# The last two up slots written out, down weights begun sooner, three h buffers, two code buffers, four x1 rows

**Trace summary.** The page is one execution under the profiler, slowest core; times in us unless marked ns, Lnnn a source line. Parts: engine busy times, 40 slices in busy tenths (PEclk is TensorE's granted clock), DMA queues, the critical chain, the costliest instruction groups (busy, mean ns, idle before and its releaser), DMA issues.

```text
span 1790.3 us, 20240 instructions
## 1 busy us (share of the span) xinstructions
PE 1650.9 (92%) x7840; PEld 789.2 (44%) x7840; DVE 1260.6 (70%) x1620; ACT 1031.7 (58%) x1116; POOL 68.7 (4%) x98
## 2 busy tenths in 40 slices
PE   6874689999999999999999999996799999999987
PEld 6762334444444444444444444442334444444433
DVE  7887656767668577676676766848469875867677
ACT  5745467676767676776766776775579661610000
POOL 3152100000000000000000000000000000000000
PEclk9997899999999999999999999998899999999999
DMA  6230023233223242332323322433544444434365
GB/s 255 79 155 33 1 88 112 89 112 130 103 98 130 71 153 88 112 130 70 131 96 104 139 102 89 144 109 111 194 172 158 180 178 154 164 118 148 101 245 210
DMA packets 76848, 226.40 MB, mean 126 GB/s; under 512 B 5200, under 2 KB 19920, under 8 KB 76240
## 3 DMA queue, kind: packets, MB, share of 16 engines
q1 hardware_dynamic: 76752, 225.10, 35.3%
HBM read 156.93 MB, written 68.16 MB: 126 GB/s over the span
## 4 chain that ended last, share of the span: by engine, by line
PE 75%; DVE 13%; DMA 4%; ACT 4%; issue 3%; SPq 0%; POOL 0%; DVEq 0%; ACTq 0%; POOLq 0%
PE ps L1379 18%; PE ps L1380 18%; PE ps L1381 18%; PE ps L1494 6%; PE ps L1496 6%; PE ps L1495 6%; ACT codes L599 2%; DVE xa L1231 1%; DMA out_dram<-xb 1%; DVE tmp L917 1%; DVE xb L1231 1%; DVE stats L845 1%; PE ps L1348 1%; DMA xb<-x_dram 1%; DMA codes<-q_dram 1%
## 5 line engine op out<-in xcount | busy, mean ns | idle before, releaser
L599 ACT ACTIVATE codes<-codes 128x1024 f32<-128x1024 f32 (+1 forms) x576 | 606.7, 1054 | 68.6 <-DMA codes<-q_dram 57.0
L1231 DVE SCALAR_TENSOR_TENSOR xb<-ps,y_back,xb 128x512 f32<-128x512 f32 x175 | 129.8, 749 | 77.3 <-PE ps L1496 72.5
L1379 PE MATMUL ps<-xa,wg 128*128 128x512 f16 x392 | 150.1, 383 | 23.5 <-DVE xa L1039 19.9
L1379 PE MATMUL ps<-xb,rw 128*128 128x512 f16 x392 | 150.5, 384 | 14.6 <-DVE rw L1076 5.8
L1379 PE MATMUL ps<-xb,wg 128*128 128x512 f16 x392 | 149.6, 382 | 9.8 <-DVE rw L1055 9.8
L1381 PE MATMUL ps<-xb,rw 128*128 128x512 f16 x392 | 150.3, 383 | 0.0
L1380 PE MATMUL ps<-xb,rw 128*128 128x512 f16 x392 | 150.2, 383 | 0.0
L1380 PE MATMUL ps<-xa,wg 128*128 128x512 f16 x392 | 150.1, 383 | 0.0
L1381 PE MATMUL ps<-xa,wg 128*128 128x512 f16 x392 | 150.0, 383 | 0.0
L1379 PE MATMUL ps<-xa,rw 128*128 128x512 f16 x392 | 149.8, 382 | 0.0
L1380 PE MATMUL ps<-xa,rw 128*128 128x512 f16 x392 | 149.8, 382 | 0.0
(11 more groups left out here) (230 smaller groups left out, 2893.3 us busy)
## 6 DMA issues: line engine op xcount, KB each, us to landing
codes<-q_dram SPq DMA_DIRECT2D x72, 512.0 KB, 4.6
absm<-a_dram SPq DMA_DIRECT2D x69, 512.0 KB, 3.7
h_dram<-rw SPq DMA_DIRECT2D x28, 1024.0 KB, 4.2
h_dram<-rw SPq DMA_DIRECT2D x28, 768.0 KB, 4.7
gs<-h_dram SPq DMA_DIRECT2D x24, 896.0 KB, 4.8
gs<-h_dram SPq DMA_DIRECT2D x16, 1344.0 KB, 5.9
xa<-h_dram SPq DMA_DIRECT2D x8, 896.0 KB, 4.7
xa<-a_dram SPq DMA_DIRECT2D x13, 512.0 KB, 5.1
```

Of the source, the lines that this page charges most:

```text
L599: fn(real, real if step else whole, ACT.Prelu, bias=at0, scale=slope, alpha=left).then_inc(bends_done, 1)
L1231: return v.scalar_tensor_tensor(out=dst, in0=ps[:, bank, :], scalar=y_back[:, 0:1], in1=dst, op0=ALU.mult, op1=ALU.add)
L1379: mm(dst, w_hi, x_hi, start=(start and kt == 0), stop=False, skip_group_check=True)
```

**Old kernel.**

| | us |
|---|---|
| median of 3 runs | 1790.79 (1790.76 to 1796.33) |
| the profiled execution | 1792.07 |
| its span | 1790.3 |
| TensorE busy | 1650.9 (92%) |
| VectorE busy | 1260.6 (70%) |
| ScalarE busy | 1031.7 (58%) |

**Computes.**

```python
x = x + _L0_attn_ref(_layernorm(x, axis=-1))
x = x + _L0_ffn_ref(_layernorm(x, axis=-1), gate_q, gate_absmax, up_q, up_absmax, down_q, down_absmax)

def _L0_ffn_ref(x, ...):
    Wg, Wu, Wd = dequant_nf4(gate...), dequant_nf4(up...), dequant_nf4(down...)   # table[code] * absmax of 64
    g, u = einsum('bsh,mh->bsm', x, Wg), einsum('bsh,mh->bsm', x, Wu)
    return x + einsum('bsm,hm->bsh', silu(g) * u, Wd)
```

**Patch.** The slots' products, the down product's arithmetic and the bytes moved stay as they are. What changes:

- ScalarE and VectorE leave their slot loops at slot 53; slots 54 and 55 are written out in another order, and the bends of jobs 57 to 60 are placed in them. `h_high(54)` moves from the slots behind ScalarE's unit 1, `h_high(55)` behind its unit 2; `h_sums(54)` comes after VectorE's unit 0, `h_low(54)` and `h_sums(55)` after unit 1, `h_low(55)` after unit 2.
- Down pair 0 takes place `a0` (in xa), free after p2(54), and pair 1 takes `g`, free after p3(53); before it was the other way round, and `a0` waited for p3(54).
- The scales of job 58 are loaded once p6(54) is done; h(0) once p5(54), h(1) once p4(54) is done. `store_h` of slots 54 and 55 goes behind `load_h(3)`.
- h has two buffers for units 0 to 3 and three from unit 4 on, and `load_h(v + 3)` is issued behind unit v. Two code buffers instead of four for the down jobs. Four row buffers instead of two.
- The first unit of each group does its four opening products for all pairs but the last, and then for the last.
- The jobs sit in other units, and ScalarE's bends in units 0 to 7 go by `STEPS`.

```diff
-UNIT_OF_JOB = {2: 60, 3: 61, 5: 62, 6: 63, 8: 64, 9: 65, 10: 66, 12: 67, 13: 68, 14: 69, 16: 70, 17: 71, 18: 72,
-               19: 73, 20: 74, 21: 75, 24: 76, 25: 77, 26: 78, 27: 79, 28: 80, 29: 81, 33: 82, 34: 83}
+UNIT_OF_JOB = {1: 60, 2: 61, 4: 62, 5: 63, 7: 64, 8: 65, 10: 66, 11: 67, 12: 68, 13: 69, 17: 70, 18: 71, 19: 72,
+               20: 73, 21: 74, 22: 75, 25: 76, 27: 77, 28: 78, 30: 79, 33: 80, 35: 81, 36: 82, 38: 83}
-PLACES = ("g", "a0", "u", "b0", "r0", "g", "a0", "u", "b0", "a1", "r0", "g", "a0", "u")
+PLACES = ("a0", "g", "u", "b0", "r0", "g", "a0", "u", "b0", "a1", "r0", "g", "a0", "a1")
+STEPS = (6, 3, 3, 6, 6, 6, 6, 4)
...
             load_after(UP_JOBS + 1)
+            sp.wait_ge(p6_done, SLOTS - 1)
+            load_absm(UP_JOBS + 2)
             load_h(0)
+            load_after(UP_JOBS + 2)
             load_h(1)
-            load_absm(DOWN_JOBS - 2)
-            load_after(DOWN_JOBS - 2)
-            load_after(DOWN_JOBS - 1)
-            store_h(SLOTS - 2)
-            store_h(SLOTS - 1)
-            load_codes(DOWN_JOBS + 2)
-            load_codes(DOWN_JOBS + 3)
+            load_after(UP_JOBS + 3)
...
-                if v < UNITS - 2 or UNITS <= v < NV - 2:
+                if v < 2:
                     load_h(v + 2)
-                elif v == UNITS - 2:
-                    load_h(UNITS)
-                    load_h(UNITS + 1)
-                if v in (4 * UNITS, 4 * UNITS + 1):
-                    load_row(v - 4 * UNITS)
+                elif v == 2:
+                    store_h(SLOTS - 2)
+                    store_h(SLOTS - 1)
+                    load_h(4)
+                    load_h(5)
+                elif v == 3:
+                    load_h(6)
+                elif v + 3 < NV:
+                    load_h(v + 3)
+                if v == NV - UNITS - 2:
+                    load_row(0)
+                elif v == NV - UNITS:
+                    for u in range(1, 4):
+                        load_row(u)
...
+            bends(UP_JOBS + 1, range(0, 4))
+            u3_copy(SLOTS - 3)
+            bends(UP_JOBS + 1, range(4, 5))
+            s1_copy(SLOTS - 2)
+            bends(UP_JOBS + 1, range(5, NB))
+            silu_first(SLOTS - 3)
+            silu_psum(SLOTS - 3)
+            bends(UP_JOBS + 2, range(0, 1))
+            u2_copy(SLOTS - 2)
+            bends(UP_JOBS + 2, range(1, 3))
+            silu_last(SLOTS - 3)
+            bends(UP_JOBS + 2, range(3, 6))
+            u3_copy(SLOTS - 2)
+            bends(UP_JOBS + 2, range(6, NB))
+            s1_copy(SLOTS - 1)
+            bends(UP_JOBS + 3, range(0, 6))
+            u2_copy(SLOTS - 1)
+            bends(UP_JOBS + 3, range(6, NB))
+            bends(DOWN_JOBS, range(0, 4))
+            u3_copy(SLOTS - 1)
+            bends(DOWN_JOBS, range(4, NB))
...
-                if t == 0:
-                    h_high(SLOTS - 1)
+                if t in (1, 2):
+                    h_high(SLOTS - 3 + t)
...
+            block_22(SLOTS - 3)
+            scale_codes(UP_JOBS)
+            sum_blocks(UP_JOBS)
+            block_11(SLOTS - 2)
+            weight_halves(UP_JOBS)
             scale_codes(UP_JOBS + 1)
             sum_blocks(UP_JOBS + 1)
+            block_12(SLOTS - 3)
+            weight_halves(UP_JOBS + 1)
             block_22(SLOTS - 2)
-            weight_halves(UP_JOBS + 1)
-            block_11(SLOTS - 1)
             scale_codes(UP_JOBS + 2)
             sum_blocks(UP_JOBS + 2)
+            block_11(SLOTS - 1)
+            weight_halves(UP_JOBS + 2)
             block_21(SLOTS - 2)
             block_12(SLOTS - 2)
-            weight_halves(UP_JOBS + 2)
             scale_codes(UP_JOBS + 3)
             sum_blocks(UP_JOBS + 3)
+            weight_high(UP_JOBS + 3)
             block_22(SLOTS - 1)
-            weight_halves(UP_JOBS + 3)
+            weight_low(UP_JOBS + 3)
             block_21(SLOTS - 1)
             block_12(SLOTS - 1)
-            h_sums(SLOTS - 2)
...
             unit(0)
+            h_sums(SLOTS - 2)
+            unit(1)
             h_low(SLOTS - 2)
             h_sums(SLOTS - 1)
-            unit(1)
+            unit(2)
             h_low(SLOTS - 1)
```

More of the change, by code:

```diff
@@ L97 @@
 GROUP_OF = [g for g in range(NG) for _ in range(UNITS)]
+GROUP_OF_PAIR = [g for g in range(NG) for _ in GROUPS[g]]
 def block_kernel(nc: bass.Bass, x, q_stream, a_stream, absmax, out, x1_mem, h_out):
@@ L115, in block_kernel @@
         xb = sb("xb", [P, 14336], F32)
[L116 removed]
+        gs = sb("gs", [P, 6272], F32)
         rw = sb("rw", [P, 9216], F32)
@@ L226, in block_kernel @@
         x_in = [sem(f"x_in{j}") for j in range(CT * B)]
-        codes_in = [sem(f"codes_in{t}") for t in range(4)]
+        codes_in = [sem(f"codes_in{t}") for t in range(2)]
         absm_in = [sem(f"absm_in{t}") for t in range(4)]
@@ L357, in wait_place @@
                 else:
-                    engine.wait_ge(d3_done, UNITS_BEFORE[pair])
+                    engine.wait_ge(d3_done, UNITS * (GROUP_OF_PAIR[pair] - 1))
         @block.sync
@@ L413, in _ @@
             load_after(3)
-            for s in range(3, SLOTS - 1):
+            for s in range(3, SLOTS - 2):
                 load_after(jobs_of(s)[0])
@@ L811, in _ @@
                 take(b1, 3, t).then_inc(first1_done, 1)
-                for k, step in left[5 * t:5 * t + 2]:
+                for k, step in now[:2]:
                     bend(k, step)
@@ L815, in _ @@
                 take(b1, 0, t).then_inc(first2_done, 1)
-                for k, step in left[5 * t + 2:5 * t + 4]:
+                for k, step in now[2:4]:
                     bend(k, step)
@@ L820, in _ @@
                 take(b5, 2, t).then_inc(first4_done, 1)
-                for k, step in left[5 * t + 4:5 * t + 5]:
+                for k, step in now[4:5]:
                     bend(k, step)
@@ L825, in _ @@
                 take(b7, 1, t).then_inc(first3_done, 1)
-                if t == 0:
-                    h_high(SLOTS - 1)
-            for k, step in left[5 * UNITS:]:
+                for k, step in now[5:]:
+                    bend(k, step)
+                if t in (1, 2):
+                    h_high(SLOTS - 3 + t)
+            for k, step in left[at:]:
                 bend(k, step)
@@ L1263, in unit @@
                 k = UNIT_OF_JOB.get(t)
-                if k is not None:
+                late = t in (UNITS - 2, UNITS - 1)
+                if k is not None and not late:
                     scale_codes(k)
@@ L1267, in unit @@
                 add_c22(t)
+                if k is not None and late:
+                    scale_codes(k)
+                    sum_blocks(k)
                 if k is not None:
@@ new lines, in _ @@
+                    for sem_free, count in free1:
+                        pe.wait_ge(sem_free, count)
+                    down(t, A11, B11, b1, True, early)
+                    for sem_free, count in free5:
+                        pe.wait_ge(sem_free, count)
+                    down(t, S1, T1, b5, True, early)
+                    for sem_free, count in free7:
+                        pe.wait_ge(sem_free, count)
+                    down(t, S3, T3, b7, True, early)
+                    for sem_free, count in free6:
+                        pe.wait_ge(sem_free, count)
```

207 lines of the change are left out of this document (123 added, 84 removed).

**Estimate beforehand.** TensorE bounds mid-slots; its gaps around the slots' end and first units, then the tail's row waits, were the targets. Gains of 24.2 + 0 + 3.4 = 27.6 us from 1790.79 give 1763.2, range 1754 to 1773.

**After the run.** The kernel now needs 1.4% less time.

| | before | after |
|---|---|---|
| median of the runs, us | 1790.78 | 1765.82 |
| range | 1789.48 to 1796.33 | 1765.24 to 1766.74 |
| the profiled execution | 1792.07 | 1765.28 |
| its span | 1790.3 | 1763.6 |

The changed kernel takes 0.9855 of the time before (95% interval 0.9834 to 0.9876), 25.0 us less. Forecast were 1763.2 us, between 1754 and 1773; the measured 1765.82 lies 2.6 us above the forecast and inside the range. On the profiled executions the difference is 26.8, forecast 27.6.

The account below looks back on a forecast made before the run.

Parts of the forecast that it names:

- The end of the slots: Slots 54 and 55: reordered bends and earlier scales of job 58 let unit 0 start at 1211.3, 13.3 us sooner.
- rival 3: Slots' end: four bends of job 60 delay u3_copy(55), costing 2 to 5 us and clock, 1766 to 1770; chance 0.10.
- The new wait in unit 2: Unit 2: TensorE waits 6.8 us at A22 for VectorE's add, since h_high(54) starts only behind unit 1's last take.
- the one in unit 3: Unit 3: add5(3) stands behind the low half of slot 55, another 1.0 us of wait.
- the walk: The prediction's step-by-step timing of the new order, using durations from the profile rows.
- h(4) goes out at 1254.9 and lands after 7.0: Unit 4: h(4), issued behind store_h(55), makes TensorE wait 4.1 us; unit 4 starts at 1261.9.
- The clock behind the gaps: TensorE from unit 2 on: each longer gap also costs 2.3 us through a slower clock.
- Groups 1 to 4: Group 1: waits of 8.0 us, about as before; later groups nearly unmoved; net taken as nothing, bound -1 to +1.
- Rival 4: Groups 1 and 4: two code buffers starve the bends; at landings of 22 us it costs 34 us, 1797; chance 0.03.
- waits of ScalarE for codes in group 1: Group 1: listed among the signs that would show the prediction wrong; no size given.
- The tail: From unit 41: 11.0 us of row waits go, but row 1 behind load_h(43) costs 7.6; 3.4 us gained.
- the loss of 4 us: Tail bound: if rows 2 and 3 share the engines with row 1, some 15 us of wait.

Follow-up runs that it names:

- after_again: The changed kernel as it is, run a second time, on the same chip as a version combining several edits: 1764.73 us, 0.9855 of before.
- b_scales58: The kernel before, with the scales of job 58 issued once p6(54) is done, ahead of h(0) and h(1): 1786.04 us, 0.9967 of before.
- a_adds_first: The changed kernel, with VectorE's adds of unit 2 ahead of h_sums(55) and job 61, and slot 54's store ahead of load_after(61): 1763.30 us.
- a_jobs_spread: The changed kernel, with down jobs spread so that no two units in a row have one in groups 1 and 4: 1759.28 us, 0.9813 of before.
- a_all2: The changed kernel with row 1, h(4), job-spreading and adds-first edits combined, jobs 65 to 69 later, adds ahead of jobs from unit 3 on: 1742.48 us.
- a_row1: The changed kernel, with row 1 of x1 loaded together with row 0 in unit 38 instead of behind h(43): 1760.21 us, 0.9823 of before.
- a_no_split: The changed kernel without the early and late parts in the first unit of each group: 1767.56 us, 0.9871 of before.
- a_h4_first: The changed kernel, with h(4) and h(5) in the first two buffers and h(4) issued ahead of the second store: 1758.29 us, 0.9818 of before.

**Why the prediction was right.**

**The end of the slots.** Right: from the last matmul of slot 55 to unit 0 it takes 6.26 us, forecast 6.25, with a gap of 0.69 before p4(55) and none before p3(55). That unit 0 also stands at 1211.29 in the trace, where 1211.3 was forecast, is luck, as both profiled executions came to slot 55's end within 0.02 us of each other; in after_again the same kernel began unit 0 at 1213.50. ScalarE's list was full to 1204.5 and then idle 0.93 us, so the bends of job 60 ahead of u3_copy held nothing up, and rival 3 did not come. b_scales58 shows 7.0 us for the scales; 6.3 are left for the order of the bends.

**Units 0 to 3.** The new wait in unit 2 was forecast as 6.8 and is 6.89, the one in unit 3 as 1.0 and is 1.08, and unit 3 begins at 1247.74 against 1247.7. a_adds_first shows that they are one chain, as the walk had it.

**Unit 4.** Mis-sized. The step "h(4) goes out at 1254.9 and lands after 7.0" was 1255.69 and 8.4: h_high(55) waited 0.59 us for the store of slot 54, which the walk had in time, and the landing was 1.4 us over the 7.0, above the 7.6 of the earlier trace rows too. The wait is 5.57 us against 4.1, with 9 slow matmuls behind it (1.9 us, forecast 2.3). Unit 5 has 0.7 us more, which the walk lacked: VectorE waited 3.29 us for the bends of job 63 and came late to its adds. Unit 8 is 2.5 us later than forecast.

The clock behind the gaps of 6.89 and 5.57: 11 and 9 matmuls at the 1.2 GHz level, 0.43 us apart instead of 0.216, 2.3 and 1.9 us.

**Groups 1 to 4.** Right in sum: group 1 takes 80.56 us against 80.79 before, taken as unchanged. The waits are 2.15, 1.34, 1.93 and 1.93, 7.35 us, forecast 8.0. That VectorE's run of jobs is the cause of the last three, and of the one in group 4, a_jobs_spread shows; the one in unit 8 stayed there (2.03) and went in a_all2, with the adds ahead of the job. Rival 4 (two code buffers starve the bends) did not come: ScalarE waits 185 us in all for codes from 1200 us on, against 47 + 34.5 before, and no wait of TensorE comes from it. The prediction had named waits of ScalarE for codes in group 1 as a sign of being wrong. Five end in it, 16.3 us in all, and the sign was badly chosen: in that group VectorE never waits for a bend.

**The tail.** Right cause, somewhat too dear: VectorE waits 6.06 us for row 1, forecast 7.6, and the gain is 4.9 against 3.4. h(43) went out at 1684.34 and row 1 was in at 1692.1, 7.8 us later where 9.0 was taken. In the earlier trace rows the second load went out 1.7 us behind the first, here 0.4; that the 1.3 us between them are the difference fits the numbers and wasn't tried. Rows 2 and 3, 2 MB behind it, did not hold it up: in the 7.8 us the engines moved 2.3 MB, of which h(43) and row 1 are 2.0. With that the trace agrees with the page of the Trainium skill named in the prediction ("DMA: Bandwidth & Descriptors", Queues, rings and completion order): the loss of 4 us, which sharing would have made, stayed out.

**The sum.** -2.5 (unit 8), +0.2, +1.5 (tail): 26.8 against 27.6 on the spans. The two larger misses go opposite ways, so the sum is better than its terms. The median is 2.6 us over the forecast, of which 1.8 are the place of the profiled execution among the runs: before it lay 1.3 above the median, after it 0.5 below.

**What to carry to other kernels.**

A wait put down to a DMA or to an engine was, three times here, a place in a queue: two moved issues on SP, of the scales of one job and of one h, are worth 7.0 and 13.6 us in the old kernel, and one more, row 1, 6.2 in the new. Before a wait is mended, follow its chain to the end: a shorter wait in unit 2 was for the most part given back in unit 3 until h(4) had another buffer and place. And where an engine's work for a unit alternates above and below the pace (11.2 us with a job and about 5.3, seven adds in a row, without, against 9.06), it is the order that costs; spreading the jobs gained 7.4 us with no work removed. An order has a price of its own, too: with the adds first in every unit one wait of 4.2 us went and eight of 0.8 to 1.8 came.

**What the runs showed of the hardware.**

The first 1200 us are the same instructions in all kernels built on the changed one, and yet unit 0 began at 1209.70 (a_row1), 1211.29 (the changed kernel) and 1214.24 (a_no_split). The windows from 100 to 200 us of the first and the last (columns as in the earlier trace rows; the sixth value is the granted clock):

```profile
100.00:200.00 100.00, 58.88 (x335) 37.61 (x333) 77.74 (x110) 45.23 (x64) 41.60 (x47) 0.85 0.16 63
```

```profile
100.00:200.00 100.00, 61.91 (x344) 40.65 (x342) 77.59 (x109) 45.31 (x64) 41.59 (x47) 0.81 0.17 63
```

The granted clock differs, 0.85 against 0.81, in a stretch where TensorE is often idle; in the first 100 us it is 0.97 against 0.95, in the third 0.91 against 0.90. Taken together, the first 300 us lack 27 us of full clock in a_row1, 30 in the changed kernel (0.97, 0.83, 0.90) and 34 in a_no_split, in the order in which their unit 0 begins. The chip isn't what differs: a_row1 and a_jobs_spread (1214.07) ran on one chip. That these 4.5 us come from the clock is likely and not shown by an experiment. They are the reason why a stretch of the trace tells more than a median here.

A second point: loads of the same 0.9 MB landed 4.4 to 6.3 us after their issue with little ahead of them (h(4) of a_h4_first 6.2, h(43) of the changed kernel 5.1), and h(4) of the changed kernel, right behind two stores and with h(5) and h(6) issued right behind it, 8.4. Which of its neighbours it was, no run tells.
